# Gated experts: every routed down product in one fp32 matmul

## The diff under test

In the gated kinds `direct(u)` is now true for every routed unit, where it was true for every third one counted from the last. The shared expert's units (tile -1) stay split. The direct units of before are 6 in each L1 and L2 layer, 11 in the first L3 layer and 6 in the last, 41 in all; now they are 112 (16 in each L1 and L2 layer, 32, and 16). For each of the 71 units that change sides, the rounding on ScalarE and the subtraction on GpSimd go, and three fp32r matmuls become one fp32 matmul. Kind L0 is not touched, and the loads and the splits of weights stay.

```diff
     def direct(u):
         b, n, tile = place(u)
-        return tile % 3 == 1 if not glu else tile >= 0 and (UNITS - 1 - u) % 3 == 0
+        return tile % 3 == 1 if not glu else tile >= 0
```

## The computation

```python
D_MODEL, FFN, N_EXPERTS, TOP_K = 128, 128, 8, 2
def _swiglu(h):
    a, b = jnp.split(h, 2, axis=-1)
    return jax.nn.silu(a) * b
hs = jnp.einsum('bsd,ndf->nbsf', x, sw1) + sb1[:, None, None, :]
shared_out = jnp.einsum('nbsf,nfd->bsd', _swiglu(hs), sw2) + sb2.sum(0)
probs = jax.nn.softmax(x @ gate_w + gate_b, axis=-1)
topk_probs, topk_idx = jax.lax.top_k(probs, TOP_K)
cw = jnp.sum(jax.nn.one_hot(topk_idx, N_EXPERTS, dtype=x.dtype) * topk_probs[..., None], axis=2)
hr = jnp.einsum('bsd,edf->ebsf', x, rw1) + rb1[:, None, None, :]
out_e = jnp.einsum('ebsf,efd->ebsd', _swiglu(hr), rw2) + rb2[:, None, None, :]
routed_out = jnp.einsum('ebsd,bse->bsd', out_e, cw)
```

## The kernel as it stood

| what | value |
|---|---|
| median of 3 runs | 2197.58 us (2194.43 to 2198.49) |
| the profiled execution | 2194.63 us, its span 2192.9 us on core 7 |
| busy in the span | PE 84%, DVE 71%, ACT 54%, POOL 16% |
| granted clock of core 7, mean | 0.930 |
| PE idle until a low part of GpSimd was there (L692 after L649), in the six gated stages | 1.0, 0.7, 3.9, 2.4, none listed, 1.7 us |
| PE idle until VectorE's L945, same stages | 3.8, 1.9, 4.0, 4.2, 2.4, 0.3 us |
| PE busy, 1987 to 2040 us (most of the first L3 layer) | 50.63 of 53 us, clock 1.00 |

### One profiled run, no edit

How to read it: one execution, slowest core, us unless ns; L and a number is a source line. 1 busy time by engine, 2 the same in 40 slices (tenths; PEclk the granted TensorE clock), 3 DMA queues, 4 the chain that set the end, 5 groups by cost and what they waited for, 6 DMA issues and landing times. The chain is left out here.

```text
span 2192.9 us, 28880 instructions; the slowest of 8 cores (2177.5 to 2192.9 us)
## 1 busy us (share of the span) xinstructions
PE 1831.5 (84%) x10514; PEld 908.0 (41%) x10514; DVE 1565.1 (71%) x2376; ACT 1183.1 (54%) x1633; POOL 355.4 (16%) x529
## 2 busy tenths in 40 slices
PE   3677888899878889997778888858888878889888
PEld 2453222266432224665435364622222633336545
DVE  5784898467478883877986668648995768737676
ACT  4874677653437775447534544326776425454443
POOL 1010231000000101001122132210000331114203
PEclk7788999999898999998999999988999989899998
DMA  0012600010030000222312131250000250003102
GB/s 13 1 18 74 152 23 10 1 54 25 2 87 16 16 1 4 64 54 70 87 58 55 23 78 43 62 103 2 16 16 1 78 167 17 16 1 108 49 1 83
DMA packets 105102, 95.81 MB, mean 44 GB/s; under 512 B 52816, under 2 KB 75776, under 8 KB 104448
## 3 DMA queue, kind: packets, MB, share of 16 engines
q1 hardware_dynamic: 104960, 93.96, 16.4%
HBM read 80.00 MB, written 13.43 MB: 43 GB/s over the span
## 5 line engine op out<-in xcount | busy, mean ns | idle before, releaser
L1810 DVE TENSOR_REDUCE a_halves<-a_ring 128x1 f32<-128x512 f32 x720 | 449.6, 684 | 52.5 <-PE a_ring L1596 51.4
L1786 ACT ACTIVATE a_prob<-a_s_ps 128x1024 f32<-128x1024 f32 x384 | 384.4, 1025 | 122.2 <-PE a_s_ps L1643 119.8
L1596 PE MATMUL a_ring<-stacks_k,stacks_q 64*128 64x512 bf16 x720 | 233.7, 399 | 34.3 <-DVE a_halves L1810 33.9
L1643 PE MATMUL a_s_ps<-stacks_q,stacks_k 64*128 64x512 bf16 x768 | 229.9, 397 | 19.4 <-ACT stacks_q L1760 13.5
L1664 PE MATMUL a_o_ps<-a_prob,v 128*9 128x512 f32 x1536 | 206.6, 610 | 18.3 <-ACT a_prob L1786 18.3
L785 ACT ACTIVATE m_held_high<-m_held 128x512 fp32r<-128x512 f32 (+1 forms) x166 | 104.4, 630 | 159.8 <-DVE m_held L955 104.0
L955 DVE TENSOR_TENSOR m_held<-m_held,m_wide 128x512 f32<-128x512 f32 x144 | 140.8, 1004 | 44.9 <-DMA m_wide<-m_in_dram 44.6
L1596 PEld LDWEIGHTS a_ring<-stacks_k,stacks_q 64*128 64x128 bf16 x720 | 55.0, 94 | 250.1 <-DVE a_halves L1810 188.6
L649 POOL TENSOR_TENSOR m_held_low<-m_held,m_held_high 128x512 fp32r<-128x512 f32 (+1 forms) x82 | 122.6, 1508 | 194.0 <-ACT m_held_high L785 193.9
L2325 ACT ACTIVATE a_prob<-a_s_ps 128x1024 f32<-128x1024 f32 (+3 forms) x96 | 74.8, 811 | 68.4 <-PE a_s_ps L2201 68.0
L2346 DVE TENSOR_REDUCE a_halves<-a_ring 128x1 f32<-128x512 f32 (+3 forms) x176 | 86.9, 554 | 21.2 <-PE a_ring L2172 13.8
(11 more groups left out here) (921 smaller groups left out, 4016.0 us busy)
## 6 DMA issues: line engine op xcount, KB each, us to landing
m_wide<-m_in_dram SPq DMA_DIRECT2D x160, 128.0 KB, 3.1
m_wide<-m_in_dram SPq DMA_DIRECT2D x64, 256.0 KB, 4.2
s_cb<-scan_rows SPq DMA_DIRECT2D x6, 1024.0 KB
s_cb<-scan_rows SPq DMA_DIRECT2D x10, 512.0 KB, 3.9
heads<-i_part SPq DMA_DIRECT2D x12, 384.0 KB, 3.4
heads<-i_part SPq DMA_DIRECT2D x36, 128.0 KB, 3.7
stacks_q<-heads SPq DMA_DIRECT2D x26, 128.0 KB, 2.8
heads<-i_part SPq DMA_DIRECT2D x12, 256.0 KB, 3.3
```

Source lines behind the costliest of these rows:

```text
L1596: mm = nc.tensor.matmul(bank_of(m)[:, 0:keys], qs[rows, g, pair, q * 128:(q + 1) * 128], ks[rows, g, pair, kh * TB:kh * TB + keys], start= ...
L1643: mm = nc.tensor.matmul(s_ps[:, use % 2, r, off:TB], ks[rows, g, pair, n * 128:(n + 1) * 128], qs[rows, g, pair, half * TB + off:(half + 1 ...
L1786: nc.scalar.activation(prob[:, slot_of[h, n], :, off:TB], s_ps[:, use % 2, :, off:TB], ACT.Exp, scale=SCALE).then_inc(s.s_read, 1)
L1810: V.reduce_max(halves[:, h % 2, kh, at:at + 1], ring[:, use % 3, 0:keys], AX.X).then_inc(s.ring_read, 1)
```

## A guess before measuring

TensorE was taken to bound the middle of the gated stages, the chain weigh, round, subtract the ends of the L2 and last layers. Layer terms plus about 1 us from faster VectorE gave -7 us: 2191 us, range 2183 to 2201.

## Timing with the edit

The kernel needs nearly the same time, 0.38% less.

The changed kernel takes 2191.95 us (median of 15 runs), the kernel before 2198.49 us in the same runs. The ratio is 0.9962 (95% interval 0.9944 to 0.9980): faster by 0.38%, some 8 us. By medians alone it is 6.5 us. The ratio leaves out the runs in which one half of the cores was granted a lower clock and was over 1% longer; the medians count them.

What follows compares the result with a forecast made beforehand.

Steps and rivals of the forecast that it cites:

- the terms of the two L3 layers: Gated L3 layers: the first was to get 3 us longer, having little idle time to give, the last 3 us shorter.
- The price: Down products on TensorE: fp32 takes 0.87 us against 0.70 split, 0.17 us for each of 71 units, 12 us in all.
- The waits that come back: TensorE's waits for GpSimd's subtractions, 9.7 us over the six gated stages, were to be removed.
- VectorE's weighing: Gated stages: weighing, 1.10 us on average while GpSimd works, should come down to 0.69 us.
- an L2 layer's end paced by the chain weigh, round, subtract: End of the L2 layers: the chain feeds TensorE too slowly; six weighings taking 6.90 us would take 4.1.
- 13 down products against a stretch of 16.6 us: End of an L2 layer: thirteen down products of 0.87 us, 11.3 us, would stand where the stretch took 16.6.
- Layer by layer: Gated layers: first L2 -3.5 us, second -2.5, last L3 -3, each L1 about 0, first L3 +3.
- The way to the other side: Slow weighing hides behind TensorE or DMA; half the waits return, 12 us is paid: 2204 us; slower by over 0.2%: 0.15.

## Looking back

### Why the prediction was right, and which terms were mis-sized

**The main cause.** The change trades a wait for work. It takes a chain of two engines (round on ScalarE, subtract on GpSimd, 1.58 us) out from before 71 down products, and pays for it with TensorE time. With the chain out and the fp32r matmuls kept, the six gated stages fell from 349.1 to 332.1 us, so the chain had cost 17.0; with the fp32 matmuls in their place they take 344.0, so these cost 11.9. The gain is made at the ends of the layers, which became 9.1 us shorter in all, while the stretches ahead of them became 4.0 us longer. The sum is 5.1 us less in the stages, and 0.9962 of the time before (0.9944 to 0.9980). The forecast was 2191 us from 2197.58; measured were 2191.95 against 2198.49. The direction and the trade were foreseen. That the number came so close was in part luck: the terms of the two L3 layers were off by 1.8 and 2.0 us in opposite directions, and the ratio itself is known to 4 us either way.

**The price, 0.17 us for each of 71 units, 12 us in all: right.** A split product took 3 x 0.23 us, an fp32 one 0.87 by the start times of the neighbours; in the changed kernel six in a row took 0.86 each. The page "FP8 and Floating Point Precision" of the Trainium skill, section "TensorE Precision Notes", says that true fp32 goes through the array four times; the trace agrees, as 0.86 us is 3.7 times the 0.23 us between fp32r matmuls. But the price is only paid where TensorE is the last to finish. With the fp32 matmuls put in while rounding and subtraction stayed, the stages rose by only 2.3 us, from 349.1 to 351.4, while TensorE's listed waits for GpSimd fell from 10.3 to 4.9: most of the longer matmuls stood in time in which TensorE had waited.

**The waits that come back, put at 9.7 us: too low; the chain was worth 17.0.** A gain of 7 us after a price of 12 asks for 19 us from the chain; beyond the waits the forecast named only faster weighing for it. By the estimate that follows, most of the difference was in the waits themselves. A listed wait leaves a part out. The end of the first L2 layer in the kernel before, timeline of core 7:

```profile
1426.50 0.40 PE L694 MATMUL J_ps<-m_held_high,L_sd_low 128*128 128x512 f32 x1
...
1428.30 0.50 PE L692 MATMUL J_ps<-m_held_high,L_wd_high 128*128 128x512 f32 x1 [1.40 <-POOL m_held_low L649]
...
1428.64 0.40 PE L693 MATMUL J_ps<-m_held_low,L_wd_high 128*128 128x512 f32 x1
```

The next matmul could have begun 0.23 us after 1426.50 and began 1.57 us later than that, though 1.40 is listed; and the one after it follows 0.34 us later in place of 0.23. So this wait cost 1.68 us, 0.28 more than its row says. With 13 such waits on that core, 11.2 us listed over all stages, that makes 11.2 + 13 x 0.28 = 14.8 us. The 9.7 also rested on one core and short windows: the median over the cores is 10.3, with 1.6 us in the first L3 layer, where none had been listed.

**VectorE's weighing, 1.10 us falling to 0.69: it happened (0.71 in the first L2 layer, mean of the cores), but was the smaller part.** With GpSimd's subtractions put back into a spare buffer that nobody reads, weighing in that layer went back to 1.11 us, while the two L2 stages rose from 106.5 to 108.5 us (before the change 111.7) and the L3 stages stayed (133.3 us for 133.4), as did the L1 stages on the four cores whose clock held (103.6 for 104.1). The same work added to the kernel without the chain and with the fp32r matmuls kept made the L2 stages 3.7 us longer at most, of the 8.5 that the chain had cost there.

The prediction had an L2 layer's end paced by the chain weigh, round, subtract, and counted on faster weighing to shorten it. That step was partly wrong. From the layer's last up product to the end of the last addition the two L2 layers took 16.5 and 16.6 us before and 13.8 in both after; with the slow weighing back they still took 13.8 and 13.9. Of the chain's links it was the subtraction that paced this end. In the kernel before, timeline of core 7:

```profile
1429.54 6.64 POOL L649 TENSOR_TENSOR m_held_low<-m_held,m_held_high 128x512 fp32r<-128x512 f32 x4 [1.29 <-ACT m_held_high L785]
...
1431.18 0.51 PE L692 MATMUL J_ps<-m_held_high,L_wd_high 128*128 128x512 f32 x1 [1.05 <-POOL m_held_low L649]
...
1432.86 0.51 PE L692 MATMUL J_ps<-m_held_high,L_wd_high 128*128 128x512 f32 x1 [0.71 <-POOL m_held_low L649]
```

GpSimd subtracts four times without a pause, 1.66 us each, and TensorE's split down products start 1.68 us apart. After the change TensorE's own work paces the end. The prediction also counted 13 down products against a stretch of 16.6 us, which holds 15: the changed kernel makes 14 direct ones and the shared expert's split one there, and the stretch took 12.9 us (1424.73 to the addition at 1437.64 on core 4) and not 11.3.

The Trainium skill's page "SBUF — State Buffer", section "SBUF: two separate sides", says that a VectorE instruction with two SBUF inputs and a GpSimd instruction that reads SBUF exclude each other. The trace agrees: weighing, with two inputs from SBUF, went from 0.69 to 1.1 us, while the product of gate and up, which reads one input from PSUM, took 0.69 us in the first L2 layer before and after.

**Layer by layer.** The forecast was -3.5 us for the first L2 layer, -2.5 for the second, -3 for the last L3 layer, 0 for each L1 layer and +3 for the first L3 layer. Measured, as means over the cores, were -3.4, -1.8, -1.2, -0.5 and +0.8, and +1.0. The two L3 terms were the mis-sized ones, in opposite directions. In the first L3 layer TensorE was busy 95% of the time, yet the chain alone gave back 2.1 us against 3.1 of price. In the last L3 layer -3 with a price of 1.7 meant that the chain was worth 4.7 us; it was worth 2.1, and the price was 0.9. The forecast had been read from core 7, on which the end of that layer (from its last up product on) took 12.4 us at a clock of 0.86; on six of the eight cores it took 11.1 at 1.00, and after the change 9.8 on all. The end of that layer can't be shorter than TensorE's own work there, ten down products in 8.74 us (changed kernel, timeline of core 4):

```profile
2167.66 8.74 PE L728 MATMUL M_ps<-m_held,L_wd_whole 128*128 128x512 f32 x20
...
2176.45 0.75 DVE L975 SCALAR_TENSOR_TENSOR both<-M_ps,L_bsd,both 128x512 f32<-128x512 f32 x1 [6.58 <-PE M_ps L728]
```

**The way to the other side** (only half of the waits return while the whole 12 us is paid, 2204 us) did not come about: the chain returned 17.0 us and not 5. What it feared of VectorE, that slow weighing hides behind other things, was largely true, but the waits for the subtraction did not hide.

**Where the gain is made.** At the ends of the layers. Cut each stage at its last up product, and the six ends together took 67.2 us before and 58.1 after, while what lies ahead of them rose from 281.9 to 285.9 us (means of the cores). Without chain and with the fp32r matmuls kept they took 54.1 and 278.0. So at the ends the chain was worth 13.1 us and the fp32 matmuls cost 4.0; ahead of them it was worth 3.9 and they cost 7.9. In keeping with this, when only the 28 products behind each layer's last gate and up products were made direct, the stages took 338.3 us, 5.7 less than with all of them. Ahead of the end the chain mostly keeps up with TensorE, and its removal returns less than the price; at the end several down products follow each other at 0.70 us, GpSimd needs about 1.6 for each split one, and its removal returns more.

**What stays open.** How the chain's 17.0 us divide exactly was not settled: the waits, estimated at 14.8 us on one core, and the contention, 3.7 us at most in the L2 layers, may overlap. In the L1 layers the contention came out between nothing (103.6 us for 104.1) and 1.7 us (101.2 for 99.5), no more than the noise. What the removed rounding on ScalarE gave by itself was not tested. All of the stage times are from one execution of each kernel.

### What to carry to other kernels

When a change swaps a wait for work on the engine that waits, find both prices apart: remove the chain with the old work kept, then add the new work. Their sum isn't what each does alone (here -17.0 and +11.9 in that order, but only +2.3 for the new work while the chain stood). Make such a swap where the helpers fall behind, here at the end of a layer, and keep the cheaper form where they are ahead.

### What was not expected of the hardware

- A GpSimd subtraction of 128x512 with the same tile as both inputs took 1.04 us at the median; with two different tiles 1.26 to 1.29 us at the least and the median, and 1.48 us on average in an L2 layer, where VectorE weighed at the same time.
- A wait of TensorE for a low part cost 0.28 us more than the idle time that its row lists: 0.17 because the row of the matmul before is 0.40 us long where the next could start after 0.23, and 0.11 because the second matmul after the wait starts 0.34 us after the first.
- With faster weighing VectorE waits more for the DMA of the spread rows: in the first L2 layer 3.2 us before and 7.5 after (medians over the cores). Little of it reached TensorE, whose waits for VectorE there were 4.1 us before and 3.8 after.
